# Two attentions and a routed feed-forward: values evicted in token order, and three small operations moved between engines

**Profile.** How to read it: one execution, slowest core, us unless ns; L and a number is a source line. 1 busy time by engine, 2 the same in 40 slices (tenths; PEclk the granted TensorE clock), 3 DMA queues, 4 the chain that set the end, 5 groups by cost and what they waited for, 6 DMA issues and landing times.

```text
span 314.4 us, 12069 instructions
## 1 busy us (share of the span) xinstructions
PE 281.5 (90%) x4744; PEld 237.2 (75%) x4744; DVE 244.3 (78%) x679; ACT 206.9 (66%) x439; POOL 103.5 (33%) x170
## 2 busy tenths in 40 slices
PE   8948897999989998998999999999999797989893
PEld 8936786698768886887787778777976685977672
DVE  0647676797889889988989898989898888474873
ACT  3726675585767676777577667667676665798644
POOL 4004122424152425243433343424323224112535
PEclk9987998799999999999999999999999799999998
DMA  7660029000010000001000100010000000531312
GB/s 240 142 169 2 2 61 257 26 4 3 19 36 0 17 14 19 0 17 33 1 0 17 33 0 0 17 33 0 0 17 17 2 2 2 202 138 44 115 57 58
DMA packets 19481, 14.26 MB, mean 45 GB/s; under 512 B 6712, under 2 KB 16960, under 8 KB 19456
## 3 DMA queue, kind: packets, MB, share of 16 engines
q1 hardware_dynamic: 18048, 13.06, 13.8%
q10 hardware_dynamic: 1280, 0.67, 1.0%
q0 software_dynamic: 128, 0.20, 0.2%
HBM read 8.66 MB, written 1.57 MB: 33 GB/s over the span
## 4 chain that ended last, share of the span: by engine, by line
PE 61%; issue 11%; DVE 9%; ACT 7%; SPq 4%; POOL 3%; DMA 2%; DVEq 0%; ACTq 0%; POOLq 0%
PE TR L1254 9%; PE AV L1023 7%; PE AV L1024 5%; PE AV L1025 5%; PE G L1097 4%; PE G L1031 4%; PE AV L1227 3%; PE SC L1076 3%; PE TR L1031 3%; PE TR L1289 3%; ACT V L327 2%; SPq L244 2%; DMA bias<-rel_scratch 2%; DVE mx L692 2%; POOL rs L578 1%
## 5 line engine op out<-in xcount | busy, mean ns | idle before, releaser
L571 POOL TENSOR_TENSOR p<-s,rc 128x512 f32<-128x512 f32 x32 | 33.3, 1043 | 46.8 <-DVE rc L674 46.8
L320 ACT ACTIVATE Y<-AV 128x512 f32<-128x512 f32 x48 | 28.6, 597 | 20.3 <-PE AV L1025 19.1
L1254 PE MATMUL TR<-wo,at 128*64 128x128 f32 x512 | 32.3, 279 | 2.7 <-issue 2.0
L1254 PEld LDWEIGHTS TR<-wo,at 128*64 128x64 f32 x512 | 28.1, 138 | 5.5 <-issue 3.2
L595 POOL TENSOR_TENSOR rs<-ve,half 128x1 f32<-128x1 f32 x16 | 8.8, 550 | 70.8 <-DVE ve L843 70.8
L1023 PE MATMUL AV<-xhi,whi 128*128 128x256 f32 x96 | 30.0, 312 | 0.1
L562 POOL TENSOR_TENSOR kbd<-ktb,headmask 128x256 f32<-128x256 f32 x32 | 18.9, 613 | 32.8 <-DVE s L697 32.8
L327 ACT ACTIVATE V<-AV 64x512 f32<-64x512 f32 x32 | 18.9, 590 | 15.4 <-PE AV L1025 14.8
L650 DVE TENSOR_TENSOR s<-SC,bias 128x512 f32<-128x512 f32 x32 | 20.6, 686 | 9.5 <-DMA bias<-rel_scratch 7.4
L1024 PE MATMUL AV<-xlo,whi 128*128 128x256 f32 x96 | 26.8, 279 | 0.0
L1025 PE MATMUL AV<-xhi,wlo 128*128 128x256 f32 x96 | 26.8, 279 | 0.0
(11 more groups left out here) (196 smaller groups left out, 770.4 us busy)
## 6 DMA issues: line engine op xcount, KB each, us to landing
wsel<-w SPq DMA_DIRECT2D x14, 257.0 KB, 2.3
ctxt<-in_ctxT SPq DMA_DIRECT2D x8, 128.0 KB, 2.3
xk<-in_x SPq DMA_DIRECT2D x8, 128.0 KB, 2.2
w<-in_W SPq DMA_DIRECT2D x1, 1024.0 KB
wsel<-in_W2T SPq DMA_DIRECT2D x1, 1024.0 KB
out_x<-x SPq DMA_DIRECT2D x16, 64.0 KB, 1.5
xt_in<-in_xT SPq DMA_DIRECT2D x7, 128.0 KB, 2.5
w<-in_Wq SPq DMA_DIRECT2D x2, 256.0 KB, 3.7
```

The costliest lines, as they stand in the source:

```text
L320: A(Y[:, :, u, :], y_bank(u).rearrange("p (a t) -> p a t", a=2), ACT.Copy).then_inc(s["y_sb"], 1)
L571: pl.tensor_tensor(p1[:, js, :, :].rearrange("p j b k -> p (j b) k"), s1[:, js, :, :].rearrange("p j b k -> p (j b) k"), rc1[:, js, :].rea ...
L1254: last = mm(TR[b * S:(b + 1) * S, 0, 0:D], at[:, j // 4, j % 4, b, :], wo[:, j, :], start=(j == 0), stop=(j == J - 1))
```

**Starting point.**

| | before |
|---|---|
| median of 3 runs | 315.95 us (315.57 to 316.18) |
| profiled execution's own time | 316.18 us |
| its span | 314.4 us |
| TensorE (PE) busy | 281.5 us, 90% |
| TensorE weight load (PEld) | 237.2 us, 75% |
| VectorE (DVE) | 244.3 us, 78% |
| ScalarE (ACT) | 206.9 us, 66% |
| GpSimd (POOL) | 103.5 us, 33% |
| chain that ended last | PE 61%, issue 11%, DVE 9%, ACT 7%, POOL 3% |

**Task.**

```python
x = layernorm(x + self_attention(x))        # 16 heads of 64, relative position bias
x = layernorm(x + local_attention(x, ctx))  # 16 heads of 8, windows of 32, causal
x = layernorm(x + routed_ffn(x))            # one of 8 experts per sequence

def self_attention(x):
    q, k, v = x @ Wq, x @ Wk, x @ Wv        # split into 16 heads
    w = softmax(q @ k.T + bias)             # no scaling
    return (w @ v) @ Wo

def local_attention(x, ctx):
    q = (x @ Wq.T + bq) * 8 ** -0.5
    k, v = ctx @ Wk.T + bk, ctx @ Wv.T + bv
    sim = where(causal & in_window, q @ k.T, float32_min)
    # the first window of 32 also looks at 32 padding keys; a row that sees
    # only masked keys counts them in its softmax's sum
    return (softmax(sim) @ v) @ Wo.T + bo
```

**Change tried.** The high and low parts of x carry 192 columns per tile, the tile's 128 tokens and again its first 64, so that `v_unit` for odd heads can take the tokens from 64 on: sequence 1, then sequence 0. Each value product is then copied whole by one ScalarE instruction. Partition half `side` now holds heads of parity side ^ b of sequence b. The scores of sequence 1 go to the other SC bank, and for b = 1 the two parities are issued in the other order; the bias tile's lower half and the slices of Wo follow. The query scaling goes from VectorE to ScalarE; so does x2's norm, for all tiles but the last two, as rs2·z2 + nb2, with nb2 from GpSimd, and it stands in the step after. The padding term goes to GpSimd in the steps. The bias load is three transfers, not two.

```diff
-        xt_in = sb("xt_in", [P, PT])
-        xhi = sb("xhi", [P, PT], F32R)
-        xlo = sb("xlo", [P, PT], F32R)
+        xt_in = sb("xt_in", [P, 2, XW])          # XW = 3 * S
+        xhi = sb("xhi", [P, 2, XW], F32R)
+        xlo = sb("xlo", [P, 2, XW], F32R)
...
-            for b in range(2):
-                sp.dma_start(bias[b * S:(b + 1) * S, :, :, :].rearrange("p j a k -> p (j a) k"),
-                             bass.AP(scratch.tensor, S - 1, [[NREL - 1, S], [S * NREL, H], [1, S]])
-                             ).then_inc(s["c_bias"], 16)
+            sp.dma_start(bias[0:S, :, :, :].rearrange("p j a k -> p (j a) k"),
+                         bass.AP(scratch.tensor, S - 1, [[NREL - 1, S], [S * NREL, H], [1, S]])
+                         ).then_inc(s["c_bias"], 16)
+            for side in range(2):
+                sp.dma_start(bias[S:P, :, side, :],
+                             bass.AP(scratch.tensor, S - 1 + (1 - side) * S * NREL,
+                                     [[NREL - 1, S], [2 * S * NREL, J], [1, S]])).then_inc(s["c_bias"], 16)
...
             def v_out(q, u, bank):
                 act.wait_ge(s["v_ps"], 4 * q + u + 1)
-                par = u % 2
-                for b in range(2):
-                    A(V[par * S:(par + 1) * S, u // 2, b, :], bank[b * S:(b + 1) * S, :], ACT.Copy
-                      ).then_inc(s["v_sb"], 1)
+                A(V[:, u // 2, u % 2, :], bank, ACT.Copy).then_inc(s["v_sb"], 1)
...
+            def qs_out(t):                        # ScalarE; after unit_out(2) in a step
+                act.wait_ge(s["q_ps"], t + 1)
+                A(qs[:, :], TR[:, 0, 0:P], ACT.Identity, bias=xbqs[:, 0:1], scale=float(np.float32(XD ** -0.5))
+                  ).then_inc(s["q_ok"], 1)
+
+            def norm2(t):                         # ScalarE; norm2(t - 2) after the copies of pt1 in step t
+                act.wait_ge(s["nb2_ok"], t + 1)
+                need(act, s["x2_keep"], t)
+                need(act, s["x2t_ps"], t)
+                A(x2s[:, :], z2[:, :], ACT.Identity, bias=nb2[:, 0:1], scale=rs2[:, 0:1]).then_inc(s["x2_ok"], 1)
...
                     elif fill and f == 0:
                         v_out(q + 1, 1, v_bank(1))
+                        v_out(q + 1, 2, v_bank(2))
...
             def scale2(t):                        # GpSimd
                 pool.wait_ge(s["ve2_ok"], t + 1)
                 pl.tensor_tensor(rs2[:, :], ve2[:, :], half[:, :], ALU.pow).then_inc(s["rs2_ok"], 1)
+                if not isinstance(t, int) or t < NT - 2:
+                    pool.wait_ge(s["rs2_ok"], t + 1)
+                    apart(pool, s["wait_apart"])
+                    pl.tensor_scalar(nb2[:, :], mv2[:, 0:1], rs2[:, 0:1], -1.0, ALU.mult, ALU.mult
+                                     ).then_inc(s["nb2_ok"], 1)
+
+            def padding(t):                       # GpSimd; after key_block in a step
+                pool.wait_ge(s["s2_mx"], 2 * t + 2)
+                need(pool, s["den_ok"], t)
+                apart(pool, s["wait_apart"])
+                pl.tensor_scalar(corr[:, :], mx2[:, :], -NEG, w0flag[:, 0:1], ALU.is_equal, ALU.mult
+                                 ).then_inc(s["corr_ok"], 1)
...
-            def values2(q, bank):                 # VectorE
-                dve.wait_ge(s["v_ps"], 4 * q + 3)
-                for b in range(2):
-                    v.tensor_copy(V[0:S, 1, b, :], bank[b * S:(b + 1) * S, :]).then_inc(s["v2_sb"], 1)
...
-                v.tensor_scalar(qs[:, :], TR[:, 0, 0:P], xbq[:, 0:1], float(np.float32(XD ** -0.5)), ALU.add, ALU.mult
-                                ).then_inc(s["q_ok"], 1)
...
-                if prev:
+                if final:
                     norm2(t - 1)                  # VectorE
...
-                toks = slice((u // 2) * P, (u // 2 + 1) * P)
+                c, toks = u // 2, slice((u % 2) * S, (u % 2) * S + P)
                 cols = slice((u % 2) * 512, (u % 2 + 1) * 512)
-                split3(bank, xhi[:, toks], xlo[:, toks], wvhi[:, cols], wvlo[:, cols]).then_inc(s["v_ps"], 1)
+                split3(bank, xhi[:, c, toks], xlo[:, c, toks], wvhi[:, cols], wvlo[:, cols]).then_inc(s["v_ps"], 1)
...
                     if f == 2:
-                        pe.wait_ge(s["v_sb"], 6 * q + 4)
+                        pe.wait_ge(s["v_sb"], 4 * q + 2)
...
-                        for par in range(2):
+                        for par in (b, 1 - b):
                             rows = slice(par * S, (par + 1) * S)
-                            last = mm(SC[b * S:(b + 1) * S, par, j * S:(j + 1) * S], Y[rows, 0, j, toks],
+                            last = mm(SC[b * S:(b + 1) * S, par ^ b, j * S:(j + 1) * S], Y[rows, 0, j, toks],
                                       Y[rows, 1, j, toks], start=True, stop=True)
...
-                        last = mm(TR[b * S:(b + 1) * S, 0, 0:D], at[:, j // 4, j % 4, b, :], wo[:, j, :],
+                        last = mm(TR[b * S:(b + 1) * S, 0, 0:D], at[:, j // 4, j % 4, b, :], wo[:, 4 * (j // 4 ^ b) + j % 4, :],
```

More of the change, by code:

```diff
@@ L34 @@
 PT = 2 * P
+XW = 3 * S
 H, HD = 16, 64
@@ L175, in build @@
         mv1, mv2 = (sb(n, [P, 2]) for n in ("mv1", "mv2"))
-        ve1, ve2, rs1, rs2 = (sb(n, [P, 1]) for n in ("ve1", "ve2", "rs1", "rs2"))
+        ve1, ve2, rs1, rs2, nb2, xbqs = (sb(n, [P, 1]) for n in ("ve1", "ve2", "rs1", "rs2", "nb2", "xbqs"))
         mv3 = sb("mv3", [P, NT, 2])
@@ L203, in build @@
             memset_done rel_ps rel_sb mask_mul mask_add w_hi w_lo wv_hi wv_lo
-            xt_ld xk_ld ctx_ld xhi_ok xlo_ok y_ps y_sb v_ps v_sb v2_sb kt_ps kt_sb vx_ps vbd_ok kbd_ok
+            xt_ld xk_ld ctx_ld xhi_ok xlo_ok y_ps y_sb v_ps v_sb kt_ps kt_sb vx_ps vbd_ok kbd_ok
             s1_ps s1_in s1_mx s1_sub s1_exp s1_sum s1_rc p1_ok pt1_ps pt1_sb av_ps at_sb wo_ps
@@ L207, in build @@
             s2_ps s2_in s2_mx s2_sub s2_exp pt2_ps pt2_sb pv2_ps corr_ok den_ok rc2_ok on_ok ot_ps ot_sb wox_ps
-            z2_ok st2_ok mv2_ok ve2_ok rs2_ok x2_ok x2_keep x2t_ps x2t_sb
+            z2_ok st2_ok mv2_ok ve2_ok rs2_ok nb2_ok xbqs_ok x2_ok x2_keep x2t_ps x2t_sb
             w2_ps w2_sb b2_ps b2_sb ohw_ok oh_ok nb3_ok out2_ok route_set lg_sub hid_ps hid_sb lg_ps lg_sb lm_ok pexp_ok ls_ok lr_ok prob_ok pm_ok ix_ok ixw0_ok ixw_ok ixr_ok sel_ok
@@ L220, in load_xt @@
                 need(sp, s["xlo_ok"], q)
-                sp.dma_start(xt_in[:, :], din["xT"][:, bass.ds(q * PT, PT)]).then_inc(s["xt_ld"], 16)
+                sp.dma_start(xt_in[:, :, :].rearrange("p c t -> p (c t)"), din["xT"][:, bass.ds(q * 2 * XW, 2 * XW)]).then_inc(s["xt_ld"], 16)
             def load_ctx(q):
@@ L309, in _ @@
             act.dma_start(onehot[:, :], din["onehot"]).then_inc(s["c_table"], 16)
-            act.dma_start(xt_in[:, :], din["xT"][:, 0:PT]).then_inc(s["xt_ld"], 16)
+            act.dma_start(xt_in[:, :, :].rearrange("p c t -> p (c t)"), din["xT"][:, 0:2 * XW]).then_inc(s["xt_ld"], 16)
             nc.scalar.preload_act_table(ACT.Exp)
@@ L315, in split_hi @@
                 need(act, s["v_ps"], 4 * q)
-                A(xhi[:, :], xt_in[:, :], ACT.Copy).then_inc(s["xhi_ok"], 1)
+                A(xhi[:, :, :], xt_in[:, :, :], ACT.Copy).then_inc(s["xhi_ok"], 1)
             def y_out(q, u):
@@ L404, in step @@
                       ACT.Copy).then_inc(s["pt1_sb"], 1)
+                if not isinstance(t, int) or t >= 2:
+                    norm2(t - 2)
                 if fill and odd:
@@ L454, in step @@
                 unit_out(2)
+                qs_out(t)
                 if final:
@@ L484, in _ @@
             v_out(0, 1, AV[:, 1, :])
+            v_out(0, 2, TR[:, 0, :])
             v_out(0, 3, TR[:, 1, :])
+            act.wait_ge(s["xbqs_ok"], 1)
             step(0, False, prev=False, q=0)
@@ L587, in step @@
                     pool.wait_ge(s["xhi_ok"], q + 2)
-                    pl.tensor_tensor(xlo[:, :], xt_in[:, :], xhi[:, :].bitcast(F32), ALU.subtract
+                    pl.tensor_tensor(xlo[:, :, :], xt_in[:, :, :], xhi[:, :, :].bitcast(F32), ALU.subtract
                                      ).then_inc(s["xlo_ok"], 1)
@@ L593, in step @@
                 key_block(t, c, q)
+                if prev:
+                    padding(t - 1)
                 pool.wait_ge(s["ve1_ok"], t + 1)
@@ L691, in max2 @@
                 dve.wait_ge(s["s2_in"], 2 * t + hh + 1)
+                if hh == 0:
+                    need(dve, s["corr_ok"], t)
                 v.tensor_reduce(mx2[:, heads(hh)], s2[:, heads(hh), :], axis=AX, op=ALU.max
@@ L736, in residual2 @@
                 dve.wait_ge(s["x1b_ok"], t + 1)
+                need(dve, s["x2_ok"], t)
                 v.tensor_tensor(z2[:, :], G[:, 1, 0:D], x1b[:, c, :], ALU.add).then_inc(s["z2_ok"], 1)
@@ L744, in variance2 @@
                 dve.wait_ge(s["st2_ok"], t + 1)
+                if not isinstance(t, int) or t < NT - 1:
+                    need(dve, s["nb2_ok"], t)
                 apart(dve, s["wait_apart"])
```

(39 more changed lines are left out.)

**After the run.** New time over old: 1.020, so slower.

The changed kernel takes 319.15 us (median of 4 runs, 318.89 to 322.66) where the kernel before took 316.06 in the same comparison (315.57 to 316.67). The ratio of the two kernels is 1.020, with a 95% interval of 1.014 to 1.027; the two medians alone give 1.010. So the change makes the kernel slower, by 3 us or more, where 3 us faster was forecast. Medians in this text are over all runs of a kernel, ratios over its faster runs alone, since in some executions the granted TensorE clock is lower and the time some 2% longer.

The account below looks back on a forecast made before the run. TensorE was taken to bound the steady loop; 0.5 us gained less 0.1 lost gives 0.4 per pair, about 3 us over seven pairs, prologue level, so 315.95 - 3 gives 313.0 us, range 309.0 to 317.0.

Parts of the forecast that it names:

- TensorE sets the pace and VectorE's relief is mostly slack: Steady loop: TensorE busy 28.57 of 30.40 us per pair; about 3.2 us taken off VectorE is mostly slack.
- The value copy ends one wait of 0.5 us per pair: TensorE's wait for ScalarE's value copy, 0.5 us per pair, should go: one copy frees the bank 0.59 us earlier.
- the waits for the masked scores and for x2's transposed copy stay: Two TensorE waits per pair, 0.5 us for VectorE's mask operation and 0.6 us before attention times values, were to remain.
- x2's norm may hold the transpose by 0.1 to 0.3 us in an even step: Even step: x2's norm, now waiting on GpSimd and ScalarE, can delay TensorE's transpose 0.1 to 0.3 us; 0.1 counted.
- The longer residual split on GpSimd: Even step: x2's norm would wait on GpSimd for a residual split half as long again; no separate size given.
- ScalarE's load stays level: ScalarE takes scalings and norms but makes four value copies of about 600 ns instead of six of 590 ns.
- The sum of 0.4 us gained per pair: Steady loop: 0.5 us gained less 0.1 lost per pair, about 3 us over seven pairs.
- The way to the other side: Scores products lose a quarter of their overlap, 0.3 us in each of 16 tiles: 318 us; slower by over 0.2%: 0.20.
- the forecast of a level prologue: Before the loop: fewer value copies against a larger first load and a third bias load, no net change.

**Why the prediction was wrong.**

The main cause: two small operations, the query scaling and the norm of x2, were moved to ScalarE at points where TensorE waits for what follows them. Together they lengthen each pair of tiles by 0.73 us (30.60 us with them, 29.87 with both put back on VectorE), more than the 0.51 us that the value copy gains over the 30.38 of the kernel before. With both put back the kernel took 311.74 us beside 314.62 of the kernel before, ratio 0.990 (0.986 to 0.995); as changed it took 319.15 beside 316.06. Of the 6.8 us between the spans of these two kernels' traces (317.4 and 310.6), 3.6 lie in the five pairs from tile 3 to tile 13 and 1.4 behind the last tile's x1 norm; the rest, 1.8, lies ahead of tile 3 and between tiles 13 and 15, where the granted clock differs too.

- TensorE sets the pace and VectorE's relief is mostly slack: right. VectorE's busy time fell by 17 us while the kernel lost 3 us or more. Moving the padding term, 225 ns a step, off VectorE changed nothing (29.87 and 29.88 us per pair).
- The value copy ends one wait of 0.5 us per pair, and the waits for the masked scores and for x2's transposed copy stay: right. With the value part alone the pair is 29.88 us, 0.50 under the kernel before, and the kernel took 311.54 us beside 315.55. The other two waits stand once a pair at 0.4 to 0.6 us in every trace.
- x2's norm may hold the transpose by 0.1 to 0.3 us in an even step, taken as 0.1 in the sum: mis-sized. The way from the masked scores to the transpose grew by 0.72 us, and TensorE waited 0.6 of it. The terms: the norm began 0.03 us after the power's end and now begins 0.64 us after it, with GpSimd's product of 264 ns and two hand-overs between; and ScalarE's norm takes 493 ns where VectorE's took 346. The longer residual split on GpSimd, which the prediction names too, had ended 0.8 us before the power began and holds nothing. Against the 0.72 stands a fourth wait of TensorE that the prediction left out: 0.3 us a pair, for the second softmax's exponential. Once TensorE comes later, that wait is gone, and it comes back, with 0.39 us, when the norm goes back to VectorE. Net the norm's move costs 0.31 us per pair, since the pair falls by that when the norm goes back.
- ScalarE's load stays level, and the sum has nothing for the query scaling there: this is the step that failed. Load was the wrong measure. The scaling stands ahead of the copy of the transposed attention output in ScalarE's order, and TensorE's output product waits for that copy once a step. Before the change the copy ran on ScalarE while VectorE did the scaling. With the scaling put back the pair fell by 0.40 us; with it left on ScalarE but behind the copy, by 0.26.
- The sum of 0.4 us gained per pair was therefore 0.5 gained less 0.31 and 0.40 lost, 0.21 us slower; the measured pair is 0.22 longer.
- The end of the kernel was left out. In the last step the scaling also holds the gelus of the second expert tile, and these a bank: from the last tile's x1 norm to the residual sum of the tile before, 4.29 us became 5.78. With that one line moved it was 4.57, so the order costs 1.2 us.
- The way to the other side that was named, the new order of the scores products: it costs nothing. 64 of them took 1.09 us in both traces, and their mean went from 228 to 221 ns. The kernel was slower for reasons that had been given too small a price or none, not for this one.
- Before the loop's steady part the changed kernel gained 0.95 us up to tile 0 and lost 1.60 from there to tile 3. The granted TensorE clock differs there between the two traces (0.91 and 0.96 of full over the first 38 us), and the kernel that differs from the changed one in its last step alone took 37.39 us up to tile 0 and 49.35 from there to tile 3, where the changed one took 37.69 and 50.13. So these two are not put down to a part of the change, and the forecast of a level prologue is neither shown nor refuted.

**What to carry to other kernels.**

Before an operation moves to an engine with spare time, list what stands behind it in that engine's order and who waits for that; the load of the engine says nothing about it. If TensorE waits for the moved result, price the whole way, with each hand-over between engines, not the operation alone. Where a change has several parts and only one ends a wait of the engine that sets the pace, keep that part and leave the others: here the value copy alone makes the kernel 1.4% faster than before (0.8 to 2.1).

**What the runs showed of the hardware.**

A norm as an activation with scale and bias both from SBUF took 493 ns for 128x128 elements, the query scaling with one of them 364 ns, and a plain copy of that shape out of PSUM 277 ns; VectorE's norm took 346. The Trainium skill, "ScalarE: Activation LUTs", section "What ACT_TABLE_LOAD costs", says that each such pointer operand adds about 93 ns to an activation; its figures make an estimate of 479 ns for the norm, and the trace, with 493, agrees within 3%. The norm reads SBUF and the other two read PSUM, so the three times are not a clean test of the operands alone.

VectorE's subtraction in the second softmax took 684 ns in the kernel before and 776 in the changed one, and GpSimd's x2 copy 399 and 661 ns. These are means: of a step's two subtractions the first stayed at about 682 ns and the second took about 887. With the norm back on VectorE both means returned to 683 and 400 ns; with only the scaling back they stayed at 784 and 654. The later norm lets the copy start during the subtraction (125.98 us, within 125.93 to 127.42 us), not during the reduction ahead of it:

```profile
125.93 1.49 DVE L732 TENSOR_TENSOR s<-s,mx 128x512 f32<-128x512 f32 x2
125.98 0.88 POOL L614 TENSOR_TENSOR x<-x2s 128x128 f32 x1 [0.86 <-ACT x2s L359]
```

By the Trainium skill, "SBUF — State Buffer", section "Who interferes with whom", a VectorE instruction with two SBUF inputs contends with a GpSimd instruction that reads SBUF, and a reduction does not. The trace agrees on both: beside the subtractions the copy takes 0.26 us longer in the mean and a step's second subtraction 0.20 us, and beside the reduction in the kernel before (124.70 us, the copy at 124.73) neither is longer.

Late in the kernel the granted clock fell to the lower of its two levels, 1.2 of 2.4 GHz, in some executions and not in others. It costs as much as the effects sought here: with the scaling behind the copy the step from the x1 norm of tile 14 to that of tile 15 took 17.64 us with a granted clock of 0.55 from 263 to 270 us, and 15.16 us in the changed kernel at 1.00. In the 7.7 us ahead of that fall TensorE had been busy for 5.46. What made it fall was not tested. This is why the pair, read at a granted clock of 1.00, decides here, and not the last microsecond of a whole run.
